# Four residual graph layers on one core: row tiles split once per product, against square blocks split once for two products

## What was changed

A is cut into 8 x 8 square blocks of 512 x 512 (1 MB). A block is loaded, split into high and low parts with one instruction each, and, where the order allows it, used at once for product p and for product p + 1 before it is dropped. Sweeps alternate in direction: in even sweeps row blocks are taken from 0 to 7, in odd ones from 7 to 0. In the strings, `m` is a block loaded for this product alone, `b` one loaded for this product and the next, and `n` a second use, for the next product, of a block that is still held. That makes 384 block steps and 244 loads. Sums for the next product that are begun early are copied to `partial` and added later.

All tiles are split; the unsplit fp32 tiles that stayed in SBUF are gone. The weight products follow A's product (A @ h, and then times W), with tokens on partitions of their result, so that layer norm uses VectorE's bn_stats and bn_aggr, and the reciprocal degree is a factor for each partition. Degrees come from a second load of A by rows, 128 transfers of 128 x 1024, which ScalarE copies in place with a running sum. The order of work of each engine, and of the DMA queue on SyncE, is worked out in the program by a list scheduler from fixed durations (`engine_orders`, not shown); all loops are unrolled.

```diff
+ROWS = 512
...
+RAW_SLOTS = 3
+SPLIT_SLOTS = 4
+ACCS = 6
+DEGREE_COLS = 1024
+DEGREE_PARTS = N // DEGREE_COLS
+DEGREE_SLOTS = 2
+BODY = ("m33 {u4}m10 m20 m30 m44 n10 n20 n30 b21 b31 b40 b41 b32 b42 {u5}m55 b50 b43 b51 b52 b53 b54 "
+        "{u6}m66 b60 b61 b62 b63 b64 b65 m77 b70 b71 b72 b73 m74 m75 m76 n74 n75 n76")
+FIRST = " ".join(f"m{r}{c}" for c in range(BLOCKS - 1, -1, -1) for r in range(min(c, 3) + 1))
+SWEEPS = [
+    FIRST + " " + BODY.replace("m33 ", "", 1).format(u4="m47 m46 m45 ", u5="m57 m56 ", u6="m67 "),
+    *["m11 m22 m00 " + BODY.format(u4="", u5="", u6="")] * 4,
+    "m11 m22 m21 m33 m31 m32 m00 m10 m20 m30 " + " ".join(
+        f"m{r}{c}" for r in range(4, BLOCKS) for c in [r, *range(r)]),
+]
+def row_at(s, i):
+    return i if s % 2 == 0 else BLOCKS - 1 - i
+LOADS = []
+STEPS = []
+for s, tokens in enumerate(SWEEPS):
+    held = {}
+    for token in tokens.split():
+        r, c = (row_at(s, int(d)) for d in token[1:])
+        if token[0] != "n":
+            held[r, c] = len(LOADS)
+            LOADS.append((r, c))
+            STEPS.append((s, r, c, held[r, c]))
+        if token[0] != "m":
+            STEPS.append((s + 1, r, c, held[r, c]))
+assert sorted(t[:3] for t in STEPS) == [
+    (p, r, c) for p in range(PRODUCTS) for r in range(BLOCKS) for c in range(BLOCKS)]
+FIRST_STEP = [min(i for i, t in enumerate(STEPS) if t[3] == l) for l in range(len(LOADS))]
+LAST_STEP = [max(i for i, t in enumerate(STEPS) if t[3] == l) for l in range(len(LOADS))]
...
+NORM = [("stats", "DVE", 800, "residual"), ("aggregate", "DVE", 360, "stats"), ("deviation", "ACT", 270, "aggregate"),
+        ("normalize", "DVE", 1120, "deviation"), ("high", "ACT", 620, "normalize"), ("low", "DVE", 630, "high")]
+FRONT = [("evacuate", "ANY", 680, None), ("post", "PE", 900, "evacuate")]
+KEEP = [("transpose", "PE", 440, "normalize"), ("keep", "ACT", 620, "transpose"), ("post_kept", "PE", 900, "keep"),
+        ("add_kept", "DVE", 1370, "post_kept")]
+BIAS = [("bias", "DVE", 680, "post"), ("residual", "DVE", 630, "bias")]
+FOLLOW = {
+    START: [("stats", "DVE", 800, None), *NORM[1:]],
+    0: FRONT + BIAS + NORM,
+    1: FRONT + [BIAS[0], ("high", "ACT", 620, "bias"), ("low", "DVE", 630, "high")],
+    2: FRONT + BIAS + NORM + KEEP,
+    3: [FRONT[0], ("transpose", "PE", 440, "evacuate"), ("high", "ACT", 620, "transpose"),
+        ("low", "DVE", 680, "high"), ("post", "PE", 900, "transpose"), ("add", "DVE", 680, "post")],
+    4: FRONT + [("add", "DVE", 680, "post"), ("stats", "DVE", 800, "add"), *NORM[1:]],
+    5: FRONT + [("divide", "DVE", 920, "post")],
+}
+QUARTER, LOAD, HIGH, LOW, SAVE, DEGREE, DEGREE_LOAD, LATENCY = 681, 3000, 1920, 2290, 620, 1200, 1500, 150
+SHARED = {"z": {"post", "post_kept"}, "turned": {"transpose"}}
+RELEASE = {"z": {"bias", "add", "divide", "add_kept"}, "turned": {"keep", "low"}}
+DEGREE_FIRST, DEGREE_EVERY = 120, 1.5
...
+            def load(l, _):
+                r, c = LOADS[l]
+                if l >= RAW_SLOTS:
+                    sp.wait_ge(low_split, PLACE["DVE"]["split_low", l - RAW_SLOTS, 0])
+                sp.dma_start(raw[:, l % RAW_SLOTS, :], adj_blocks[r * BLOCKS + c]).then_inc(
+                    raw_loaded[l % RAW_SLOTS], 16)
...
+            def load_rows(d, _):
+                tile, part = divmod(d, DEGREE_PARTS)
+                if d >= DEGREE_SLOTS:
+                    sp.wait_ge(degree_summed, d - DEGREE_SLOTS + 1)
+                sp.dma_start(adj_row[:, d % DEGREE_SLOTS, :],
+                             adj_rows[tile, :, part * DEGREE_COLS:(part + 1) * DEGREE_COLS]).then_inc(
+                                 row_loaded[d % DEGREE_SLOTS], 16)
...
+            def split_high(l, _):
+                act.wait_ge(raw_loaded[l % RAW_SLOTS], 16 * (l // RAW_SLOTS + 1))
+                if l >= SPLIT_SLOTS:
+                    act.wait_ge(block_used, LAST_STEP[l - SPLIT_SLOTS] + 1)
+                nc.scalar.activation(a_high[:, l % SPLIT_SLOTS, :], raw[:, l % RAW_SLOTS, :],
+                                     ACT.Copy).then_inc(high_split, 1)
+            def degree(d, _):
+                tile, part = divmod(d, DEGREE_PARTS)
+                act.wait_ge(row_loaded[d % DEGREE_SLOTS], 16 * (d // DEGREE_SLOTS + 1))
+                rows = adj_row[:, d % DEGREE_SLOTS, :]
+                nc.scalar.activation(rows, rows, ACT.Copy,
+                                     accum_out=degrees[:, tile, part:part + 1]).then_inc(degree_summed, 1)
...
+            def evacuate(p, r):
+                act.wait_ge(block_used, GROUPS[p, r, "m"][-1] + 1)
+                if last := before(p, r):
+                    act.wait_ge(posted, PLACE["PE"]["post", *last])
+                nc.scalar.activation(y[:, parity(p, r), :], acc_bank((p, r, "m")),
+                                     ACT.Copy).then_inc(y_copied, 1)
...
+            def split_low(l, _):
+                dve.wait_ge(high_split, PLACE["ACT"]["split_high", l, 0])
+                nc.vector.tensor_tensor(a_low[:, l % SPLIT_SLOTS, :], raw[:, l % RAW_SLOTS, :],
+                                        a_high[:, l % SPLIT_SLOTS, :].bitcast(F32),
+                                        ALU.subtract).then_inc(low_split, 1)
...
+            def bias(p, r):
+                dve.wait_ge(posted, PLACE["PE"]["post", p, r])
+                wait_t_free(dve, "bias", p, r)
+                nc.vector.tensor_tensor(subs(t_of("bias", p, r)), subs(z[:]),
+                                        b[:, p:p + 1, :].to_broadcast([P, KT, P]),
+                                        ALU.add).then_inc(biased, 1)
+            def residual(p, r):
+                dve.wait_ge(biased, PLACE["DVE"]["bias", p, r])
+                nc.vector.scalar_tensor_tensor(columns(x, r), t_of("bias", p, r), 0.0, columns(x, r),
+                                               ALU.max, ALU.add).then_inc(x_ready, 1)
...
+            def stats_of(p, r):
...
+                for s in range(KT):
+                    step = nc.vector.bn_stats(stats[:, parity(p, r), s, :], subs(columns(x, r))[:, s, :])
+                step.then_inc(stats_ready, 1)
...
+            def normalize(p, r):
...
+                for s in range(KT):
+                    step = nc.vector.tensor_scalar(subs(u[:, k, :])[:, s, :], subs(columns(x, r))[:, s, :],
+                                                   moments[:, k, s, 0:1], rstd[:, k, s:s + 1],
+                                                   ALU.subtract, ALU.mult)
+                step.then_inc(normalized, 1)
...
+            def divide(p, r):
+                if PLACE["DVE"]["divide", p, r] == 1:
+                    invert_degrees()
+                dve.wait_ge(posted, PLACE["PE"]["post", p, r])
+                for s in range(KT):
+                    step = nc.vector.scalar_tensor_tensor(
+                        subs(columns(x, r))[:, s, :], subs(z[:])[:, s, :],
+                        inverse[:, r * KT + s:r * KT + s + 1], subs(columns(x, r))[:, s, :],
+                        ALU.mult, ALU.add)
+                step.then_inc(out_ready, 1)
...
+            def post(p, r):
+                wait_y(pe, p, r)
+                wait_z_free(pe, "post", p, r)
...
+                for s in range(KT):
+                    step = nc.tensor.matmul(subs(z[:])[:, s, :], subs(y[:, parity(p, r), :])[:, s, :], POST[p],
                                             start=True, stop=True)
+                step.then_inc(posted, 1)
...
+            for i, (p, r, c, l) in enumerate(STEPS):
+                group = group_of(i)
+                out = acc_bank(group)
+                first, last = GROUPS[group][0] == i, GROUPS[group][-1] == i
+                if first and BEFORE[group]:
+                    wait_evacuated(pe, BEFORE[group])
+                if g_count(p, c) > g_seen:
+                    g_seen = g_count(p, c)
+                    pe.wait_ge(g_ready, g_seen)
+                for k in range(KT):
+                    while follow and follow[0][0] <= KT * i + k:
+                        _, step, q, row = follow.pop(0)
+                        steps[step](q, row)
+                    high = columns(a_high[:, l % SPLIT_SLOTS, :], k)
+                    low = columns(a_low[:, l % SPLIT_SLOTS, :], k)
+                    g_at = slice((c * KT + k) * P, (c * KT + k + 1) * P)
+                    if k == 0 and FIRST_STEP[l] == i:
+                        pe.wait_ge(high_split, PLACE["ACT"]["split_high", l, 0])
+                    nc.tensor.matmul(out, g_high[p % 2][:, g_at], high, start=first and k == 0, stop=False)
+                    nc.tensor.matmul(out, g_low[p % 2][:, g_at], high, start=False, stop=False)
+                    if k == 0 and FIRST_STEP[l] == i:
+                        pe.wait_ge(low_split, PLACE["DVE"]["split_low", l, 0])
+                    step = nc.tensor.matmul(out, g_high[p % 2][:, g_at], low, start=False,
+                                            stop=last and k == KT - 1)
+                step.then_inc(block_used, 1)
```

(189 more changed lines are left out.)

625 lines of the change are left out of this document (263 added, 362 removed).

## The computation

```python
h = relu(layernorm(x));  x = x + relu(A @ (h @ W0) + b0)                       # product 0
h = relu(layernorm(x))
g = relu(A @ (h @ W1) + b1);  x = x + relu(A @ (g @ W2) + b2)                  # products 1, 2
h = relu(layernorm(x))
T1 = A @ h                                                                     # product 3
T2 = 2 * (A @ T1) - h                                                          # product 4
x = x + h @ K0 + T1 @ K1 + T2 @ K2 + b3
h = relu(layernorm(x))
x = x + (A @ h) / sum(A, axis=-1) @ W3                                         # product 5
```

## Baseline

| what | value |
|---|---|
| time, median of 3 executions (lowest, highest) | 1224.17 us (1223.01, 1226.87) |
| span of the profiled execution, from first to last instruction | 1222.2 us |
| mean granted TensorE clock | 0.999 |
| PE busy | 1207.1 us (99%) |
| PEld busy | 954.0 us (78%) |
| DVE busy | 1040.0 us (85%) |
| ACT busy | 888.2 us (73%) |
| HBM read, mean rate | 384.24 MB, 316 GB/s |

### One profiled run, no edit

The page is one execution under the profiler, slowest core; times in us unless marked ns, Lnnn a source line. Parts: engine busy times, 40 slices in busy tenths (PEclk is TensorE's granted clock), DMA queues, the critical chain, the costliest instruction groups (busy, mean ns, idle before and its releaser), DMA issues.

```text
span 1222.2 us, 17773 instructions
## 1 busy us (share of the span) xinstructions
PE 1207.1 (99%) x5376; PEld 954.0 (78%) x5376; DVE 1040.0 (85%) x930; ACT 888.2 (73%) x1030; POOL 3.0 (0%) x10
## 2 busy tenths in 40 slices
PE   7999999999999999999999999999999999999997
PEld 5778878787887887787878778778777787877875
DVE  3899998988988998888876878779887989898996
ACT  6877777777777767777867677767677677777774
POOL 0000000000000000000000000000000000000000
PEclk9999999999999999999999999999999999999999
DMA  7799998989999998798888899899988989899994
GB/s 273 268 334 349 359 333 315 339 320 343 344 340 347 343 338 311 259 315 289 295 303 292 316 340 344 315 351 319 323 303 305 311 281 345 296 334 327 353 330 158
DMA packets 106315, 386.92 MB, mean 317 GB/s; under 512 B 11936, under 2 KB 11936, under 8 KB 106272
## 3 DMA queue, kind: packets, MB, share of 16 engines
q1 hardware_dynamic: 104976, 382.25, 87.6%
q0 software_dynamic: 576, 2.10, 0.5%
q10 hardware_dynamic: 720, 2.03, 0.5%
HBM read 384.24 MB, written 2.10 MB: 316 GB/s over the span
## 4 chain that ended last, share of the span: by engine, by line
PE 96%; DVE 1%; DMA 1%; ACT 1%; issue 1%; POOL 0%; DVEq 0%; POOLq 0%; SPq 0%; ACTq 0%
PE acc L659 79%; PE acc L570 8%; PE centered L570 3%; PE g_psum L608 3%; PE centered L592 2%; PE centered L625 1%; PE g_psum L625 1%; DMA raw<-adj_tiles 1%; DVE a_low L541 1%; DMA x<-x_t 0%; ACT scratch L350 0%; PE g_psum L606 0%; DVE scratch L499 0%; DVE g_low L467 0%; ACT a_high L405 0%
## 5 line engine op out<-in xcount | busy, mean ns | idle before, releaser
L541 DVE TENSOR_TENSOR a_low<-raw,a_high 128x1024 fp32r<-128x1024 f32 x720 | 850.4, 1220 | 120.9 <-ACT a_high L405 108.6
L405 ACT ACTIVATE a_high<-raw 128x1024 fp32r<-128x1024 f32 x720 | 758.0, 1063 | 259.8 <-PE acc L659 154.9
L659 PE MATMUL acc<-a_high,g_high 128*128 128x512 f32 x1440 | 477.3, 413 | 1.4 <-DVE a_low L541 0.8
L659 PE MATMUL acc<-a_low,g_high 128*128 128x512 f32 x1440 | 445.1, 390 | 0.0
L659 PE MATMUL acc<-a_high,g_low 128*128 128x512 f32 x1440 | 443.9, 389 | 0.0
L659 PEld LDWEIGHTS acc<-a_high,g_high 128*128 128x128 f32 x1440 | 268.1, 188 | 85.8 <-issue 31.8
L659 PEld LDWEIGHTS acc<-a_high,g_low 128*128 128x128 f32 x1440 | 270.3, 188 | 58.1
L659 PEld LDWEIGHTS acc<-a_low,g_high 128*128 128x128 f32 x1440 | 270.2, 188 | 57.9
L530 DVE TENSOR_TENSOR h<-h,raw 128x1024 f32 (+1 forms) x104 | 126.6, 1217 | 0.0
L570 PE MATMUL acc<-kept,g_whole 128*128 (+1 forms) x192 | 90.1, 591 | 0.0
L570 PEld LDWEIGHTS acc<-kept,g_whole 128*128 128x128 f32 x192 | 36.1, 188 | 28.4 <-issue 25.0
(11 more groups left out here) (57 smaller groups left out, 244.1 us busy)
## 6 DMA issues: line engine op xcount, KB each, us to landing
raw<-adj_tiles SPq DMA_DIRECT2D x720, 512.0 KB, 5.2
kept<-adj_tiles SPq DMA_DIRECT2D x8, 512.0 KB, 6.6
out_t<-x POOLq DMA_DIRECT2D x4, 512.0 KB, 5.1
x<-x_t ACTq DMA_DIRECT2D x3, 512.0 KB, 11.0
x<-x_t SPq DMA_DIRECT2D x1, 512.0 KB, 5.5
w<-weights ACTq DMA_DIRECT2D x1, 448.0 KB, 6.9
b<-biases ACTq DMA_DIRECT2D x1, 2.0 KB, 8.0
```

The source lines that it names most:

```text
L405: nc.scalar.activation(a_high[:, k % SPLIT_SLOTS, :], raw_tile(j), ACT.Copy).then_inc(high_ready, 1)
L541: nc.vector.tensor_tensor(a_low[:, slot, :], raw_tile(j), a_high[:, slot, :].bitcast(F32), ALU.subtract).then_inc(low_ready, 1)
L659: step = nc.tensor.matmul(y[:, s:s + BANK], g, a[:, slot, s:s + BANK], start=j == 0 and part == 0, stop=False)
```

## On the chip

Faster: a run takes 4.5% less time than it did.

The changed kernel took 1169.82 us (median of 4, 1165.44 to 1171.46), the kernel before 1223.72 us beside it; the ratio is 0.9551, with a 95% interval of 0.9528 to 0.9573. That is 54 us or 4.5% less.

What follows compares the result with a forecast made beforehand. TensorE was taken to bound the kernel: 1105 to 1113 us of work, plus 10 us for single-use blocks, 10 for start, 6 for the end and some 12 for waits; forecast 1142 us, range 1115 to 1185.

Steps and rivals of the forecast that it cites:

- 10 + 10 + 6 + 12 us: Added to TensorE's work: 10 us for single-use blocks, 10 start, 6 last epilogue and store, some 12 for shared-queue waits.
- The main cause of the gain: TensorE, busy 99% before, gets less work: about 17 us on the adjacency, more in the epilogue (145 us before).
- The sum of TensorE's work: After the change: 1045 us of split products, 53 us of weight products, at most 15 us of transposes; 1105 to 1113 us.
- the 145 us: TensorE's busy time before, outside split products (979 us) and unsplit tiles (83 us), roughly 1207 - 979 - 83.
- the smaller number of loads: On the DMA queue: loads fall from 387 MB to 244 blocks of 1.05 MB plus 67 MB of rows, about 327 MB.
- a block takes 2.9 us, against 2.72 us of one block step: Where blocks serve one product only, chiefly the first 33, transfers set the pace; 10 us added.
- some 12 for waits while rows and blocks share the queue: TensorE waits some 12 us while row loads for the degrees and block loads share one DMA queue.
- the counter-case that the prediction named: Three raw slots, about 9.5 us each, 3.2 us per block, starve TensorE in single-use runs; near 1240 us; slower 0.04.
- 357 GB/s: The DMA queue's rate when full, from 382 MB moved at an 87.6% share in the kernel before.
- start and last epilogue: At the ends of the span: 10 us for start, 6 us for the last epilogue and store.
- The splits did not bound: High and low splits of 244 of 2048 columns take at most 595 us on VectorE and 519 us on ScalarE.

## Afterwards

### Why the prediction was right, and where it was off

The forecast was 1142 us, with a range of 1115 to 1185 us, and a kernel clearly faster. Measured were 1169.8 us: the direction and the range held, the likeliest time was 28 us too low. The terms that the forecast names sum to 1143 to 1151 us (1105 to 1113 us of TensorE's work, and 10 + 10 + 6 + 12 us), so that 1142 us lies a little under its own sum.

**The main cause of the gain held.** TensorE was busy 99% of the span before and set the time, and the change gives it less to do: the layer norm's centering and variances, the degrees and the spreading of row factors leave it, so that its small products fall from about 138 to 57 us, and the unsplit fp32 tiles (83 us) become split ones (65 us more). That is about 99 us less work, of which 40 us were given back as waits and 2 us at the ends of the span; the profiled executions differ by 56 us, the medians by 54 us. Both directions were tested. With the weight products issued twice, 50 us more work for TensorE and nothing else, the changed kernel took 1201.0 us, 31 us more. With the unsplit tiles of the kernel before cut to 64 of 512 columns, 61 us less work, that one took 1181.9 us, 42 us less. So TensorE's work is what the time follows, at 60 to 70% and not at 100%; for the change itself, 54 of 99 us, it is 55%.

**The sum of TensorE's work held.** The forecast was 1105 to 1113 us of work; the starts of matmuls give 1043.7 + 57 = 1101 us. One reading in it was off without harm to the sum: of the 145 us that it put down to centering, variances, degrees and spreading before, 53 us were weight products and transposes, which the kernel before had as well.

**That the double use of blocks is needed was not said, and it is.** The prediction treated the smaller number of loads as a relief of a queue that was not the limit. With every block used for one product only, by rows, and the engines' orders worked out anew, the kernel took 1366.9 us, slower than the one before by 143 us, with 474 MB moved and 5% of the chain on TensorE. As this kernel stands, with its second load by rows, the products saved on TensorE would be worth nothing without the second use. A block took 3.15 us in that run before the row loads began and 3.84 us beside them, so that by estimate (384 x 3.15 = 1210 us and the ends) little would be left of the gain without the row loads too; that was not run.

**The terms that were mis-sized are those of the waits.** The prediction let the transfer rate of the queue set the pace where a block serves one product only ("a block takes 2.9 us, against 2.72 us of one block step") and added 10 us for that, and "some 12 for waits while rows and blocks share the queue". Both terms were priced too low, the first because something else set the pace.
- Where blocks are used once, it was not the transfers that set the pace but three raw slots: load 4.9 us, high part 1.9 us and low part 2.3 us in series make 9.2 us with the hand-overs, and a third of it is 3.06 us a block. That is the counter-case that the prediction named, with 3.2 us, and left out of the sum. It holds in the first 140 us (20 us of waits) and again in the last product (9.5 us), which was not priced at all. With a fourth slot, in the place of the row buffer, the kernel took 15.9 us less than with three and the rows left out, and the queue rose from 348 to 373 GB/s between 60 and 100 us. Of the waits in the first 140 us the fourth slot took away 10 us, of those in the last product 6 us; some 11 us at the start stayed with four slots too, and their cause was not tested. And 357 GB/s, taken from the busy share of the kernel before, was not the full rate of the queue for these blocks. The Trainium skill says in "Perfetto Trace Analysis", section "Optimization Strategy", that a gap which repeats on the engine that should be saturated can mean too little SBUF for the next tile; the trace agrees: up to 140 us TensorE stands 16 times before a low part, 11.2 us in all, and with the fourth slot 6 times, 3.8 us in all.
- The second load by rows cost 20.5 us (18.4 us between the profiled executions), not 12: without it the kernel took 1149.3 us. With the sums kept over resident data and only the loads left out it took 1148.3 us, so ScalarE's 160 us of sums are free, and the transfers cost. The chain of waits at 413 to 434 us of the changed kernel shows one way in which they do: ScalarE stands in order before a row tile that lands 6.4 us after its issue, the block's high part waits behind it, and TensorE runs dry for 4.4 us. How much of the 20.5 us is that order, and how much is the shared queue, stays open; no run separates the two.

Taken together, start and last epilogue came out at 12.4 and 3.9 us (10 and 6 forecast), and the waits at 49 us (22 forecast). 1101 + 12.4 + 49 + 3.9 = 1166 us, the span of the profiled execution. Of the 49 us, 18 us went with the row loads and 16 us with the fourth slot; 14 us stayed.

**The splits did not bound**, as forecast: 558 us on VectorE and 467 us on ScalarE, for 595 and 519 us at most.

### What to carry to other kernels

When work leaves the engine that sets the time, its share in the new time is bounded by what feeds it: take some work away or put some back and see how much comes through, before pricing the change at its full length (here 60 to 70%). Price a ring of buffers by its loop, the time from load to release over the number of slots, and not by the transfer rate alone; here 9.2 us over three slots, 3.06 us a block, against 2.72 us of use. And look at what stands behind a transfer that an in-order engine waits for: at 413 to 434 us rows that were needed only at the end held back a block that was needed now, though how much of the rows' 20.5 us came about in that way was not measured.

### What the runs showed of the hardware

- An fp32 product is two records on TensorE. From start to start, at the full clock, a record takes 0.43 us at 512 columns, and 0.11 us alike at 128 columns, at 64 and at 1. Cutting a tile's products from 512 to 64 columns in the kernel before therefore left 0.46 us of 1.73 us, and not an eighth.
- The queue moved 368 GB/s over 721 us (399 to 1120 us) in the kernel with single use. The Trainium skill, in "DMA: Bandwidth & Descriptors", section "Specifications", gives about 358 GB/s as the limit of a core at the HBM; on this one core the measured rate is higher, and the measurement decides. The same page's section "Bandwidth" has 425 GB/s for a transfer of 16 MB with the other core of the pair idle; no run here reached that over a long stretch.
- After the gap of 4.4 us on TensorE its granted clock was 1.2 GHz for 3.4 us, products 0.43 us apart. The gap thus cost about 1.7 us more than its own length (3.4 us at half rate). The four executions of the changed kernel spread in the same way: the two of 1171.5 and 1171.4 us had a mean granted clock of 0.993, that of 1165.4 us 0.998, and 0.005 x 1170 = 5.9 us is nearly the whole spread of 6.0 us. Without the row loads the clock was 0.999 in all four executions, so that part of what those loads cost is time at the lower clock.
